# Four phases of a four-layer image network: wider value products in global attention, unrolled local attention, a deeper ring in the Fourier transform

## What was changed

- Phase ends: the semaphores are cleared by five engines in turn and no longer by SyncE alone.
- Global attention: the products of the high part take all 129 value columns (65 and 64 before, in two products) and sum in two banks; VectorE adds the two halves of each sum. The rows of maxima go through the two banks of the maxima and are copied to the query operand by VectorE, not by ScalarE. VectorE's subtraction moves between the two maximum reductions of a step. A head's result is stored in four parts.
- Local attention: the loop over pairs of heads is unrolled to 512 straight steps; windows, queries, keys and masks are loaded in smaller parts and another order; the last chunk of keys has only its real rows, and the clearing of buffers for it goes; results are stored in halves; the load of a head beyond the last is left out.
- Width transform: four sets of buffers in place of two; stores are issued by ScalarE, loads by SyncE.

```diff
-        for sem in self.used:
-            self.nc.sync.sem_clear(sem)
+        nc = self.nc
+        engines = (nc.sync, nc.scalar, nc.vector, nc.tensor, nc.gpsimd)
+        for k, sem in enumerate(self.used):
+            engines[k % len(engines)].sem_clear(sem)
...
-    COL_STEP, ROW_STEP, COPY_STEP = 7, 8, 12
+    COL_STEP, ROW_STEP = 7, 8
+    assert ROW_STEP == KP - EARLY
+    ITEMS = 2 * UNITS + 2
+
+    def item_of(m, k, x):
+
+
+        return ITEMS * m + 2 * k + x - (2 if k == 0 and not (isinstance(m, int) and m == 0) else 0)
+
+    def rows_item(m, x):
+        return ITEMS * (m + 1) + x
-        o_sum = ph.sb("o_sum", [P, QT, hd + 1])
+        o_sum = ph.sb("o_sum", [P, QT, vw])
+        o_all = ph.sb("o_all", [P, QT, hd])
-        o_ps = ph.ps("o_ps", [P, 512])
-        row_ps = ph.ps("row_ps", [P, GT])
+        o_ps = [ph.ps(f"o_ps{x}", [P, 512]) for x in range(2)]
...
-            def max_half(base, k, x, u, q0):
+            def max_half(m, k, x, u, q0):
 
                 tq, c = k // KC, k % KC
-                if not (isinstance(base, int) and base + k < 1):
-                    pe.wait_ge(mx_read, 2 * (base + k) + x - 1)
+                item = item_of(m, k, x)
+                if not (isinstance(item, int) and item < 2):
+                    pe.wait_ge(mx_read, item - 1)
                 pe.matmul(mx[x][:, :], q_hl[u][:, bass.ds(q0 + tq * P, P)],
                           k_hh[u][:, (2 * c + x) * 512:(2 * c + x + 1) * 512],
                           start=True, stop=True).then_inc(mx_ready, 1)
 
             def max_rows(mj):
                 pe.wait_ge(cols_ready, mj + 1)
-                for tq in range(QT):
-                    last = pe.matmul(row_ps[:, tq * P:(tq + 1) * P], max_cols[:, tq, :], id16[:, :],
-                                     start=(tq == 0), stop=(tq == QT - 1), skip_group_check=True)
-                last.then_inc(rows_ready, 1)
+                for x in range(2):
+                    pe.wait_ge(mx_read, rows_item(mj, x) - 1)
+                    for t in range(2):
+                        last = pe.matmul(mx[x][:, t * P:(t + 1) * P], max_cols[:, 2 * x + t, :], id16[:, :],
+                                         start=(t == 0), stop=(t == 1), skip_group_check=True)
+                    last.then_inc(mx_ready, 1)
...
                     for tq in range(QT):
                         cols = slice(tq * P, (tq + 1) * P)
-                        o = o_ps[:, tq * (hd + 1):(tq + 1) * (hd + 1)]
+                        o = o_ps[tq // 2][:, tq % 2 * vw:(tq % 2 + 1) * vw]
                         hi, lo = p_hi[kp % RING][:, h, cols], p_lo[kp % RING][:, h, cols]
-                        pe.matmul(o, hi, vt[u][:, kt, 0:hd + 1], start=(kt == 0 and tq == 0), stop=done,
+                        pe.matmul(o, hi, vt[u][:, kt, :], start=(kt == 0 and tq % 2 == 0), stop=done,
                                   skip_group_check=True)
-                        pe.matmul(o[:, 0:hd], hi, vt[u][:, kt, hd + 1:vw], start=False, stop=done,
-                                  skip_group_check=True)
-                        last = pe.matmul(o, lo, vt[u][:, kt, 0:hd + 1], start=False, stop=done,
+                        last = pe.matmul(o[:, 0:hd + 1], lo, vt[u][:, kt, 0:hd + 1], start=False, stop=done,
                                          skip_group_check=True)
...
                         if kp + AHEAD == KP:
-                            pe.wait_ge(q_ready, j + 2)
+                            pe.wait_ge(mx_read, rows_item(j + 1, 1) + 1)
                         next_scores = ((j + 1) * KP, kp + AHEAD - KP), ahead[0]
                     for h in range(2):
                         score_half(*next_scores[0], h, *next_scores[1])
-                        max_half((j + n) * UNITS, k, h, *ahead[n - 1])
...
-            def rows_to_q(mj, u, q0):
-                act.wait_ge(rows_ready, mj + 1)
-                act.activation(q_hm[u][hd:P, bass.ds(q0, GT)], row_ps[hd:P, :], ACT.Copy).then_inc(q_ready, 1)
-
-            def attend(j, u_next, q_next):
-                for kp in range(LEAD, KP + LEAD):
...
+            for j in blocks_of(act):
+                for kp in range(LEAD, KP + LEAD):
+                    high(kp)
+                    whole(j * KP, kp + 1)
+
+                act.wait_ge(block_done, j + 1)
+                act.wait_ge(block_out, j + FREE)
+                for x in range(2):
+                    last = act.activation(o_sum[:, 2 * x:2 * x + 2, :],
+                                          o_ps[x][:, 0:2 * vw].rearrange("p (t f) -> p t f", f=vw), ACT.Copy)
+                last.then_inc(sums_out, 1)
...
-            OWN = 3
-
-            def reduce_half(base, k, x):
-                dve.wait_ge(mx_ready, 2 * (base + k) + x + 1)
+            OWN = 4
+
+            def reduce_half(m, k, x):
+                dve.wait_ge(mx_ready, item_of(m, k, x) + 1)
                 part = 2 * (k % KC) + x
                 dve.tensor_reduce(part_max[:, k // KC, part:part + 1], mx[x][:, :], AX.X, ALU.max).then_inc(mx_read, 1)
 
             def max_to_cols(mj, steps):
-                dve.wait_ge(mx_read, (mj + 1) * 2 * UNITS)
+                dve.wait_ge(mx_read, item_of(mj, UNITS - 1, 1) + 1)
                 steps.link(dve.tensor_reduce(neg_max[:, :], part_max[:, :, :], AX.X, ALU.max, negate=True))
                 steps.link(dve.tensor_scalar(max_cols[:, :, hd], neg_max[:, :], 1.0 / STAT, None, ALU.mult))
                 dve.scalar_tensor_tensor(max_cols[:, :, hd + 1], neg_max[:, :], 1.0 / STAT, max_cols[:, :, hd],
                                          ALU.mult, ALU.subtract).then_inc(cols_ready, 1)
 
+            def rows_to_q(mj, u, q0):
+                for x in range(2):
+                    dve.wait_ge(mx_ready, rows_item(mj, x) + 1)
+                    dve.tensor_copy(q_hm[u][hd:P, bass.ds(q0 + x * (GT // 2), GT // 2)],
+                                    mx[x][hd:P, 0:GT // 2]).then_inc(mx_read, 1)
...
-            def attend(a, j, u, qb):
+            def attend(a, j, u, qb, u_next, q_next):
                 steps = Chain(dve, dve_steps, 2 + OWN * j)
                 for kp in range(KP):
                     n, k = unit_of(kp)
-                    for x in range(2):
-                        reduce_half((j + n) * UNITS, k, x)
+                    reduce_half(j + n, k, 0)
                     if kp + 1 < KP:
                         low(j, kp + 1)
                     else:
                         low(j + 1, 0)
+                    reduce_half(j + n, k, 1)
+                    if kp == ROW_STEP:
+                        rows_to_q(j + 1, u_next, q_next)
                     if kp == COL_STEP:
                         max_to_cols(j + 1, steps)
                 dve.wait_ge(sums_out, j + 1 + FREE)
                 steps.link(dve.reciprocal(rden[:, :], o_sum[:, :, hd]))
                 den = rden[:, :].rearrange("p (t o) -> p t o", o=1).broadcast_to([P, QT, hd])
-                dve.wait_ge(head_stored[u], 16 * a + FREE)
-                dve.tensor_tensor(o_head[u][:, bass.ds(qb * QT, QT), :], o_sum[:, :, 0:hd], den,
+                dve.wait_ge(head_stored[u], 16 * STORES * a + FREE)
+                steps.link(dve.tensor_tensor(o_all[:, :, :], o_sum[:, :, 0:hd], o_sum[:, :, hd + 1:vw], ALU.add))
+                dve.tensor_tensor(o_head[u][:, bass.ds(qb * QT, QT), :], o_all[:, :, :], den,
                                   ALU.mult).then_inc(block_out, 1)
                 assert steps.n == OWN
 
...
-    PARTS = 4
-    assert PARTS == HG
+    PARTS = 8
+    STEPS = B * heads // 2 * N
+    ASIDE = 3
...
+    def keys_of(ch):
+        return rows_of(ch) * wc
...
-        CONSTS = 1 + SB
+        CONSTS = 1 + 2
+
+        def load_window(eng, b, x, t, ch):
+
+            img = v[b * S:(b + 1) * S, x * HG * vw:(x + 1) * HG * vw].rearrange("(r c) f -> r c f", c=W)
+            _, _, r0, c0 = patch_origin(t, k)
+            n, a = rows_of(ch), r0 + cr * ch
+            eng.dma_start(vwin[x][0:n * wc, t * NC + ch, :],
+                          img[a:a + n, c0:c0 + wc, :]).then_inc(v_loaded[x][t * PARTS // PATCHES], 16)
+
+        def load_mask(eng, vr):
+            eng.dma_start(mask[:, 3 * vr:3 * vr + 3, :],
+                          masks[3 * vr:3 * vr + 3].rearrange("v p n -> p v n").bitcast(BF16)).then_inc(mask_in[vr], 16)
...
-            def values(pair, n, b, x, a):
+            def values(s):
+                pair, n = divmod(s, N)
                 u, t = n // PATCHES, n % PATCHES
+                group, a = divmod(pair, PAIRS)
+                b, x = divmod(group, NHG)
...
+            def load_first(ts):
+                for t in ts:
+                    for ch in range(NC - 1):
+                        load_window(sp, 0, 0, t, ch)
+
+            load_head(0, 0, 0, EARLY_TOKENS, 0, EARLY_ROWS * W, first_loaded)
+            load_first(range(4))
+            load_head(0, 0, EARLY_TOKENS, S, EARLY_ROWS * W, S)
+            load_first(range(4, PATCHES // 2))
             load_head(1, 1)
```

(146 more changed lines are left out.)

189 lines of the change are left out of this document (89 added, 100 removed).

## What the kernel has to compute

```python
qkv = jnp.einsum('bhwc,cd->bhwd', xn, w_qkv)
...
atten = jnp.einsum('bihd,bjhd->bijh', q, k) * scale
atten = jax.nn.softmax(atten, axis=2)
res = jnp.einsum('bijh,bjhd->bihd', atten, v)
```

## Where the time went without the edit

| | |
|---|---|
| time, median of 3 runs | 5574.29 us (5573.16 to 5577.85) |
| profiled execution: time, span | 5586.52 us, 5584.7 us |
| TensorE (PE) busy | 4677.5 us, 84% |
| VectorE (DVE) busy | 3887.4 us, 70% |
| ScalarE (ACT) busy | 3819.2 us, 68% |
| GpSimd (POOL) busy | 2429.7 us, 44% |
| granted TensorE clock, mean | 0.914 |

### One profiled run, no edit

How to read it: one execution, slowest core, us unless ns; L and a number is a source line. 1 busy time by engine, 2 the same in 40 slices (tenths; PEclk the granted TensorE clock), 3 DMA queues, 4 the chain that set the end, 5 groups by cost and what they waited for, 6 DMA issues and landing times. The chain is left out here.

```text
span 5584.7 us, 145469 instructions
## 1 busy us (share of the span) xinstructions
PE 4677.5 (84%) x49125; PEld 3030.6 (54%) x49125; DVE 3887.4 (70%) x7259; ACT 3819.2 (68%) x5887; POOL 2429.7 (44%) x3046
## 2 busy tenths in 40 slices
PE   6669888996764657887967699999999999999997
PEld 4356665663531435665644355555555555555555
DVE  5569886663113547883436688888888888888883
ACT  5469884441222758885725399888989899989893
POOL 4322223330001433333316366666666666666664
PEclk9789998997676878998978799999999999999999
DMA  4455542114336345652226600101010101010105
GB/s 139 144 115 127 116 90 66 56 57 131 80 88 172 125 129 124 140 108 86 84 86 220 177 0 13 26 7 32 1 38 1 39 1 38 1 39 1 38 1 192
DMA packets 561336, 436.68 MB, mean 78 GB/s; under 512 B 225947, under 2 KB 541469, under 8 KB 548893
## 3 DMA queue, kind: packets, MB, share of 16 engines
q1 hardware_dynamic: 561053, 432.94, 29.9%
HBM read 273.11 MB, written 159.74 MB: 78 GB/s over the span
## 5 line engine op out<-in xcount | busy, mean ns | idle before, releaser
L594 POOL TENSOR_TENSOR ga_p_lo<-ga_p,ga_p_hi 128x512 f16<-128x512 f32 x1281 | 1462.5, 1158 | 877.1 <-DVE ga_p_lo L764 822.2
L749 DVE TENSOR_REDUCE ga_part_max<-ga_mx 128x1 f32<-128x512 f32 x2096 | 1367.6, 686 | 198.7 <-PE ga_mx L610 194.8
L705 ACT ACTIVATE ga_p<-ga_st 128x1024 f32<-128x1024 f32 x1027 | 1051.0, 1023 | 245.1 <-PE ga_st L628 194.7
L708 ACT ACTIVATE ga_p_hi<-ga_st 128x1024 f16<-128x1024 f32 x1026 | 1045.8, 1019 | 0.4
L646 PEld LDWEIGHTS ga_o_ps<-ga_v,ga_p_hi 128*128 128x128 f16 x8192 | 755.7, 96 | 294.8 <-issue 156.6
L646 PE MATMUL ga_o_ps<-ga_v,ga_p_hi 128*128 128x65 f16 x8192 | 862.4, 193 | 28.5 <-DVE ga_p_lo L764 27.3
L648 PE MATMUL ga_o_ps<-ga_v,ga_p_hi 128*128 128x64 f16 x8192 | 861.7, 195 | 2.3 <-issue 2.3
L650 PE MATMUL ga_o_ps<-ga_v,ga_p_lo 128*128 128x65 f16 x8192 | 856.8, 192 | 4.6 <-issue 4.6
L610 PE MATMUL ga_mx<-ga_k_hh,ga_q_hl 128*128 128x512 f16 x2096 | 805.5, 385 | 61.9 <-DVE ga_part_max L749 36.2
L626 PE MATMUL ga_st<-ga_q_hl,ga_k_hh 128*128 (+1 forms) x2054 | 782.4, 381 | 11.9 <-issue 10.9
L648 PEld LDWEIGHTS ga_o_ps<-ga_v,ga_p_hi 128*128 128x128 f16 x8192 | 760.6, 97 | 44.3 <-issue 4.3
(11 more groups left out here) (237 smaller groups left out, 8854.9 us busy)
## 6 DMA issues: line engine op xcount, KB each, us to landing
l_q<-qk_local SPq DMA_DIRECT2D x136, 256.0 KB, 5.5
l_k<-qk_local SPq DMA_DIRECT2D x136, 256.0 KB, 7.3
qk_local<-f_qks SPq DMA_DIRECT2D x128, 256.0 KB, 2.8
v_local<-f_vs SPq DMA_DIRECT2D x32, 520.0 KB, 3.1
att_local<-l_o SPq DMA_DIRECT2D x32, 512.0 KB, 5.2
t_a<-att_local SPq DMA_DIRECT2D x32, 512.0 KB
x<-t_y SPq DMA_DIRECT2D x128, 128.0 KB
f_x<-x SPq DMA_DIRECT2D x32, 512.0 KB, 3.9
```

The costliest lines, as they stand in the source:

```text
L594: pool.tensor_tensor(p_lo[kp % RING][:, h, :], p32[kp % RING][:, h, :], p_hi[kp % RING][:, h, :], ALU.subtract).then_inc(low_pool, 1)
L705: act.activation(p32[kp % RING][:, :, :], st[kp % ST][:, :, :], ACT.Exp, scale=exp_scale)
L708: act.activation(p_hi[kp % RING][:, :, :], st[kp % ST][:, :, :], ACT.Exp, scale=exp_scale).then_inc(exp_done, 1)
L749: dve.tensor_reduce(part_max[:, k // KC, part:part + 1], mx[x][:, :], AX.X, ALU.max).then_inc(mx_read, 1)
```

## On the chip

Faster: a run takes 2.2% less time than it did.

The changed kernel takes 5450.08 us (median of 4 runs, 5445.58 to 5455.14), the kernel before 5573.73 us in the same comparison: a ratio of 0.9779, 95% interval 0.9762 to 0.9796. That is 124 us less, inside the range of the prediction.

What follows compares the result with a forecast made beforehand. The prediction took load waits to limit local attention and the transforms, and ScalarE's exponentials to nearly fill global attention's steps. Gains of 95 + 35 + 10 + 10 = 150 us gave 5425 us, range 5335 to 5525 us.

Steps and rivals of the forecast that it cites:

- the 95 us predicted: Local attention, both phases: gain from mask waits (45 us), window waits (25 us) and drains between pairs of heads (25 us).
- Masks, 45 us expected: Start of both local attentions: splitting masks and loading first windows early gains some 45 of 54 us of mask waits.
- Windows, 25 us expected: Local attention: TensorE's 74 us of waits for value windows are partly a matter of bytes; a third, 25 us, gained.
- Drains, 25 us expected: Local attention: drains between the pairs of heads go with the loop, estimated at 25 us gained.
- Transforms, 35 us expected: Width transforms: four sets of buffers and a second issuing engine hide a third of 107 us of load waits, 35 us.
- Phase ends, 10 us expected: Phase ends: spreading the clearing of semaphores gains 10 us, an estimate without a profile row.
- Global attention, 10 us of gain expected: Global attention: fewer products and a ScalarE copy saved, but VectorE's extras hold back maxima and TensorE; only 10 us gained.
- the way to the other side: Global attention: VectorE's additions and bank hand-over cost 3 us in each of 64 blocks, 192 us, giving 5626 us; slower 0.08.

## Afterwards

### Why the prediction held in sum and was wrong in its parts

The time fell from 5574 to 5450 us; 5425 us was predicted, with a range of 5335 to 5525 us. The main cause is that two stages no longer stop and start. The width transforms got four sets of buffers and fell by 71 us in the trace; with two sets and all else changed, the kernel took 5510 us, 60 us more (54 us in the trace). Local attention fell by 70 us: with the pipeline run empty between pairs of heads the kernel took 5474 us, 24 us more, and with the old order of the first loads 5469 us, 19 us more. Global attention worked against this: with its old form in the changed kernel the time was 5433 us, so the new form lost 17 us. Differences of this kind are good to some 10 us: measured against the kernel before in the same comparison each time, the four are 51, 17, 16 and 28 us.

That the sum came out is partly luck. In the traces local attention gave 25 us less than the 95 us predicted, the transforms 36 us more than 35, the phase ends 3 us more than 10, and global attention lost 20 us in place of gaining 10. The errors nearly cancel.

- **Masks, 45 us expected.** The step was: the wait for masks at the start of each local attention is 27 us long, so splitting the masks gains most of it. It failed because a wait names only what landed last: in the kernel before the first keys landed at 253.6 us and the masks at 255.8 us, 2.2 us later. The changed kernel waits 19.4 and 18.3 us for the first keys in the same place, and its scores begin only 7 and 8 us sooner. With the old order of loads put back alone, masks and windows together, the kernel took 19 us more.
- **Windows, 25 us expected.** TensorE's waits for value windows fell from 44.9 to 33.1 us and from 28.7 to 19.8 us, 21 us in all, near the 25 us. That they come out of the total one for one is not shown.
- **Drains, 25 us expected.** 24 us measured (23 us in the trace), with the straight code kept and only the order of the work at the ends of pairs put back. The jumps of the loop, not counted in the prediction, had a part too: TensorE stood still at them for 14.5 us in the kernel before, and ScalarE loaded its table again six times, 1.28 us each. Of local attention's 70 us the drains and the order of loads, each put back alone, account for 24 + 19 = 43 us; the other 27 us, which the jumps and the finer parts of the windows share, are not split by a run.
- **Transforms, 35 us expected.** The direction and the cause were right, but the gain was 71 us, twice the term. Of 107 us of waits 45 us went, where a third was counted; the DMA engines now run full (324 and 352 GB/s against 199 and 218 GB/s). And the products became 28 us shorter as the granted clock rose from 0.66 to 0.91 and 0.83; the prediction took their 104 us as fixed. Whether slower products would have held up the loads was not tried.
- **Phase ends, 10 us expected.** The pauses at phase ends other than those into local attention became 13 us shorter. That includes the results stored in smaller parts, so the clearing of semaphores alone has no number.
- **Global attention, 10 us of gain expected.** It lost 20 us in the trace. The step was: VectorE's addition and copies eat up nearly all that the wider products and the copy taken from ScalarE give. It failed twice: the extras cost far more than they were given, and the part that mattered most, the place of VectorE's subtraction, had no term. Put alone into the old phase, the new order takes global attention from 2314 to 2245 us and the kernel to 5368 us. The rest of the changed phase then costs 90 us: 2245 against 2335 us. With the old order it costs 138 us, 2452 against 2314 us, or 2.2 us a block. So the way to the other side that the prediction named, 3 us a block for additions and hand-over, was nearer than its term, and what kept it out of the result was the moved subtraction.

Why the order helps has two readings, and no run parts them. The first is the low part of a step, which goes from ScalarE to VectorE, then to GpSimd, then to TensorE. With the subtraction between two reductions it ends one reduction, about 0.65 us, sooner; TensorE's waits for low parts, 27.1 us over all blocks before, are gone. The second is that the order shifts VectorE's short operations against GpSimd's. The operation that scales the maxima (4 elements in each partition) took 1140 ns before and 412 ns after. Before (start, us, engine, what):

```profile
3605.93 1.15 DVE L754 TENSOR_SCALAR ga_max_cols<-ga_neg_max 128x4 f16<-128x4 f32 x1
...
3605.87 1.16 POOL L594 TENSOR_TENSOR ga_p_lo<-ga_p,ga_p_hi 128x512 f16<-128x512 f32 x1 [0.81 <-DVE ga_p_lo L764]
```

After:

```profile
3529.12 0.41 DVE L759 TENSOR_SCALAR ga_max_cols<-ga_neg_max 128x4 f16<-128x4 f32 x1
...
3528.35 1.16 POOL L607 TENSOR_TENSOR ga_p_lo<-ga_p,ga_p_hi 128x512 f16<-128x512 f32 x1 [0.81 <-DVE ga_p_lo L775]
```

Both times it ends when GpSimd's subtraction ends (3607.08 and 3607.03 us, 3529.53 and 3529.51 us): it starts 0.06 us behind the start of that in one case and 0.77 us in the other. Ahead of the first block, where it meets no subtraction of GpSimd, it takes 176 ns. The Trainium skill, "SBUF — State Buffer", section "Who interferes with whom", says that a VectorE operation of this kind can need a pair of ports that GpSimd holds for a whole instruction; the trace agrees. The closing product of a block became shorter as well: 1268 ns with the old order and 667 ns with the new one in the old phase (medians). The two operations together became 84 us shorter over 63 blocks, VectorE's busy time in the phase fell from 2007 to 1927 us, and the phase by 69 us. So this second reading alone is large enough for the whole gain.

Why the rest costs has two readings as well, as no run took the hand-over alone. The rows of maxima now pass through the two banks that the maxima use, so TensorE must wait until VectorE has read both: 83.6 us over all blocks, where the rows with a bank of their own waited 1.3 us under the same order. ScalarE stops for 2.10 us in a block there; with the bank kept it spends 0.59 us on its copy. The 82 us between TensorE's two waits are nearly the 90 us that the phase lost. But VectorE also has more to do: the copies of the rows (54 us) and the addition (some 46 us), less what the shorter closing product saves (some 14 us). It is busy for 2017 us against 1927, 90 us more, just what the phase lost; this is the prediction's own mechanism, VectorE's extras holding back the maxima. Which of the two would be left without the other is not shown. The bank was given up for the wider products, and what these gained by themselves is not seen: TensorE streams the same columns. A kernel with the wider products and a bank of its own for the rows was not tried: the change gave that bank up to make room for the second sum.

### What to carry to other kernels

Where several engines are nearly full, the order of short pieces on one of them can be worth more than the work that is removed: here one moved line was worth 66 us, and the products, banks and copies around it cost 83 us, so a change made of several parts should be timed in parts. A wait names only the last arrival; before its length is counted as a gain, look at what landed just ahead of it: here 2.2 us lay between the two, in a wait of 27 us. In a loop of load, compute and store whose DMA engines are not full (63% and 83% busy here), more sets of buffers are worth trying early: here two more took 54 us off 168.

### What was not expected of the hardware

- A VectorE operation on 4 elements a partition lasted 1140 or 412 ns by where it fell against GpSimd's subtraction of 1.16 us, and ended with that within 0.05 us both times; beside no subtraction it lasted 176 ns.
- Where an outer loop over straight code started anew, TensorE and ScalarE stood still for 4.4 to 5.4 us, in each of the two local attentions; at the other six ends TensorE lost under half a microsecond each. At three of the seven ends ScalarE loaded its table again, 1.28 us each time.
- The mean granted clock in the forward width transform rose from 0.66 to 0.91 with four sets of buffers, though the program asked for the same products. With two sets, and the stores issued by ScalarE, it was 0.80.
